# v made once per token and placed by DMA, biases inside the projections, and fewer small VectorE steps, in a fused transformer kernel on one core

## What was changed

The normed x sums to zero over its 128 features, so with the last column of a weight subtracted from the others the last feature is not needed; its row of the transposed x is set to one, and that row of the weight holds the bias. v is made once per token with two products of 128 columns, copied flat into v_s, and sixteen transfers on the sync queue place its rows twice into v_win, whose layout changes. The output store, two turns later in the sync engine's order than the loads, comes after them. The root is seven steps in place of nine (one of third order, one Newton step, with a factor that goes into the scale of the scores), the shift of the softmax is split once per tile of 16 in place of twice per 8, the scale of the full attention's scores lies in its weights, and five one-element memsets per sequence are left out. The orders of all engines are new; of those only the sync engine's is shown.

```diff
-    A_SCALE = float(HD) ** -0.5
+    A_SCALE = float(HD) ** -0.5 / ROOT_LIFT ** 2
...
+        w_z = sb("w_z", [P, 3, D])
...
-        v_win = sb("v_win", [P, V_RING, NW, HP, 2, VW])
+        v_s = sb("v_s", [P, TILES, D])
+        v_win = sb("v_win", [P, V_RING, NW, 2, VW, HP])
...
+            for i, w in enumerate((bq, bk, bv)):
+                sp.dma_start(w_z[:, i, D - 1:D], bass.AP(w.tensor, w.offset, [[1, P], [1, 1]])).then_inc(w_loads, 16)
...
+            def place_v(T):
+                T.wait(done["v_evac"], LAG_A1)
+                T.wait(done["pv"], LAG_A1 + V_RING, 2 * TILES)
+                q = T.seq(LAG_A1)
+                if q == 0:
+                    sp.wait_ge(zeroed, 2)
+                for e in range(2):
+                    rows = v_win[WIN * e:WIN * e + WIN, q % V_RING, :, e, 0:HD, :].rearrange("p w d h -> p w (d h)")
+                    for j in range(NJ):
+                        own = v_s[QD * j:QD * j + QD, :, e * D // 2:e * D // 2 + D // 2]
+                        sp.dma_start(rows[QD:, j::NJ], own).then_inc(done["v_placed"], 16)
+                        n = TILES if j + 1 < NJ else TILES - 1
+                        sp.dma_start(rows[0:QD, j + 1::NJ], own[:, 0:n]).then_inc(done["v_placed"], 16)
...
-                if T.on(LAG_A1): load_x(T)
-                if T1.on(LAG_F[1]): store(T1)
+                if TE.on(LAG_A1): load_x(TE)
+                if T.on(LAG_A1): place_v(T)
+                if T2.on(LAG_F[1]): store(T2)
...
-                copy(a_xt[:, QD:], ps_m[:, 0:L]).then_inc(done["a_xt"], 1)
+                copy(a_xt[0:D - 1, QD:], ps_m[0:D - 1, 0:L]).then_inc(done["a_xt"], 1)
...
-                T.wait(done["pv"], LAG_A1 + V_RING, 2 * TILES)
-                for j in range(2):
-                    q = slice(WIN * j, WIN * j + WIN)
-                    z = copy(v_win[q, T.seq(LAG_A1) % V_RING, :, :, j, 0:HD], ps_m[q, :].rearrange("p (w h d) -> p w h d", w=NW, h=HP))
-                z.then_inc(done["v_evac"], 1)
+                if T.seq(LAG_A1):
+                    act.wait_ge(done["v_placed"], V_PARTS * T.seq(LAG_A1))
+                copy(v_s[:].rearrange("p i d -> p (i d)"), ps_m[:, 0:L]).then_inc(done["v_evac"], 1)
...
-                dve.memset(scratch[:], 0.0)
...
+            dve.memset(a_xt[96:P], 1.0)
...
+                for i in range(3):
+                    z = dve.tensor_scalar(w_z[:, i, 0:D - 1], w_raw[:, i, 0:D - 1], w_raw[:, i, D - 1:D], None, ALU.subtract)
...
-            def smax_part1(T, i, b):
-                T.wait(done["s_shift"], LAG_A2 + 1, 2 * TILES, 2 * i + b + 1)
-                T.wait(done["mx"], LAG_A2, 2 * TILES, 2 * i + b + 1)
-                dve.tensor_copy(mx1[:, i, b * 8:b * 8 + 8], mx[:, i, b * 8:b * 8 + 8]).then_inc(done["mx1"], 1)
-            def smax_part2(T, i, b):
-                T.wait(done["mx1"], LAG_A2, 2 * TILES, 2 * i + b + 1)
-                dve.tensor_tensor(mx2[:, i, b * 8:b * 8 + 8], mx[:, i, b * 8:b * 8 + 8], mx1[:, i, b * 8:b * 8 + 8],
-                                  ALU.subtract).then_inc(done["mx2"], 1)
+            def smax_part1(T, i):
+                T.wait(done["s_shift"], LAG_A2 + 1, 2 * TILES, 2 * i + 2)
+                T.wait(done["mx"], LAG_A2, 2 * TILES, 2 * i + 2)
+                dve.tensor_copy(mx1[:, i], mx[:, i]).then_inc(done["mx1"], 1)
+            def smax_part2(T, i):
+                T.wait(done["mx1"], LAG_A2, TILES, i + 1)
+                dve.tensor_tensor(mx2[:, i], mx[:, i], mx1[:, i], ALU.subtract).then_inc(done["mx2"], 1)
...
-            def newton_a(T, j):
+            def root_a(T, j):
...
-            def newton_b(T, j):
+            def root_b(T, j):
                 a1_step(T, f"a{j}")
-                dve.scalar_tensor_tensor(rs_b[:], rs_a[:], -0.5, ms_x[:], ALU.mult, ALU.mult).then_inc(done["a1_vec"], 1)
-            def newton_y(T, j):
-                a1_step(T, f"b{j}")
-                dve.scalar_tensor_tensor(rs_y[:, j + 1], rs_b[:], 1.5, rs_y[:, j], ALU.add, ALU.mult
+                dve.scalar_tensor_tensor(rs_b[:], rs_a[:], (1.0, -0.5 / ROOT_LIFT ** 2)[j], ms_x[:], ALU.mult, ALU.mult
+                                         ).then_inc(done["a1_vec"], 1)
+            def root_c(T):
+                a1_step(T, "b0")
+                dve.scalar_tensor_tensor(rs_c[:], rs_b[:], -10.0 / 3.0, rs_b[:], ALU.add, ALU.mult
+                                         ).then_inc(done["a1_vec"], 1)
+            def root_y(T, j):
+                a1_step(T, ("c0", "b1")[j])
+                dve.scalar_tensor_tensor(rs_y[:, j + 1], (rs_c, rs_b)[j][:], (5.0, 1.5)[j], rs_y[:, j], ALU.add, ALU.mult
...
-            def b_max_scaled(T):
-                T.wait(done["b_vec"], LAG_B, len(B_STEPS), B_STEPS.index("nm") + 1)
-                T.wait(done["b_p"], LAG_B + 1, TILES)
-                dve.tensor_scalar(b_bias[:], b_nm[:], B_SCALE, None, ALU.mult).then_inc(done["b_bias"], 1)
...
-                    T.wait(done["v_evac"], LAG_A2)
+                    pe.wait_ge(done["v_placed"], V_PARTS * (T.seq(LAG_A2) + 1))
...
-                mm(ps_m[:], ones[:], bias_rows[:, 0:2 * D].unsqueeze(1).to_broadcast([P, TILES, 2 * D]), True, False)
                 for i in range(TILES):
-                    z = mm(ps_m[:, i * L:i * L + L], a_xt[:, QD + i * P:QD + i * P + P], wqk_t[:], False, True)
+                    z = mm(ps_m[:, i * L:i * L + L], a_xt[:, QD + i * P:QD + i * P + P], wqk_t[:])
...
-                for e in range(2):
-                    mm(ps_m[WIN * e:WIN * e + WIN, :], ones[:, 0:WIN],
-                       view(bias_rows[:], 2 * D + e * HD, (0, NW), (2 * HD, HP), (1, HD)), True, False)
-                for w in range(NW):
-                    for e in range(2):
-                        z = mm(ps_m[WIN * e:WIN * e + WIN, w * WIN:w * WIN + WIN],
-                               a_xt[:, QD * w:QD * w + WIN], view(wv_t[:], e * HD, (2 * HD, HP), (1, HD)), False, True)
+                for i in range(TILES):
+                    z = mm(ps_m[:, i * P:i * P + P], a_xt[:, QD + i * P:QD + i * P + P], wv_t[:])
```

More of the change, by code:

```diff
@@ L32 @@
 RSQRT_SEED = 0x5F3759DF
+ROOT_LIFT = 8.0 / 3.0
 FP4_BLOCK = 16
@@ L147, in build @@
         wd_t = sb("wd_t", [P, FC, D])
[L148 to L152, removed]
+        w_z = sb("w_z", [P, 3, D])
+        bias = sb("bias", [P, D])
+        bias_parts = sb("bias_parts", [P, 3, D], BF16)
+        bias_rest = sb("bias_rest", [P, 2, D])
+        bias_row = sb("bias_row", [P, 2, D], BF16)
+        bias_rows = sb("bias_rows", [P, D], BF16)
         ones = sb("ones", [P, P], BF16)
@@ L178, in build @@
         ms, ms_x = sb("ms", [P, NR]), sb("ms_x", [P, NR])
-        rs_y = sb("rs_y", [P, 4, NR])
+        rs_y = sb("rs_y", [P, 3, NR])
         rs_a = sb("rs_a", [P, NR])
         rs_b = sb("rs_b", [P, NR])
+        rs_c = sb("rs_c", [P, NR])
         qk_n = sb("qk_n", [P, TILES, 2, D])
-        v_win = sb("v_win", [P, V_RING, NW, HP, 2, VW])
+        v_s = sb("v_s", [P, TILES, D])
+        v_win = sb("v_win", [P, V_RING, NW, 2, VW, HP])
         q_t = sb("q_t", [P, L])
@@ L255, in build @@
             a_aggr a_ve a_rstd a_nb a_xn a_xt_ps a_xt qk_ps qk_clipped qk_sq a1_vec qk_n
-            v_ps v_evac qk_t_ps q_t k_st s_half s_ps mx mx1 mx2 s_shift p pt_ps pt pv a2_vec o_t_ps o_t a_out y1
-            b_vec b_aggr b_ve b_rstd b_nb b_xn b_xt_ps b_xt b_tv_ps b_tv b_s_ps b_bias b_p b_pt_ps b_pt b_out y3""".split()
+            v_ps v_evac v_placed qk_t_ps q_t k_st s_half s_ps mx mx1 mx2 s_shift p pt_ps pt pv a2_vec o_t_ps o_t a_out y1
+            b_vec b_aggr b_ve b_rstd b_nb b_xn b_xt_ps b_xt b_tv_ps b_tv b_s_ps b_p b_pt_ps b_pt b_out y3""".split()
         for c in range(2):
@@ L260, in build @@
                 h_inv f_hs f_hlift f_hr f_hq f_gate f_up f_tanh f_g f_h f_ht_ps f_ht f_down y_out""".split()]
-        A1_STEPS = "stats ms x y0 a0 b0 y1 a1 b1 y2 a2 b2 y3".split()
+        A1_STEPS = "stats ms x y0 a0 b0 c0 y1 a1 b1 y2".split()
         A2_STEPS = "o_rs o_n o_bad o_ok".split()
@@ L268, in build @@
         zeroed, ident_made, tri_made, win_made = (sem(n) for n in ("zeroed", "ident_made", "tri_made", "win_made"))
-        w_ps, w_evac, bw_ps, bw_evac, bias_made = (sem(n) for n in ("w_ps", "w_evac", "bw_ps", "bw_evac", "bias_made"))
+        w_centred, w_ps, w_evac, bw_ps, bw_evac, bias_made = (sem(n) for n in ("w_centred", "w_ps", "w_evac", "bw_ps", "bw_evac", "bias_made"))
         k_mask_made, ffn_scale, ffn_step = (sem(n) for n in ("k_mask_made", "ffn_scale", "ffn_step"))
@@ L278, in build @@
         block = ctx.enter_context(nc.Block())
-        N_ROWS, N_W, N_B, N_FFN = 16 * 6, 16 * 4, 16 * 3, 16 * (2 * FC + 1)
+        V_PARTS = 16 * 2 * 2 * NJ
+        N_ROWS, N_W, N_B, N_FFN = 16 * 3, 16 * 7, 16 * 3, 16 * (2 * FC + 1)
         @block.sync
@@ L285, in _ @@
             sp.dma_start(x_ln[:, 0], x_v[0]).then_inc(done["x_loaded_0"], 16)
-            rows = [(bias[:, 0, :], bq), (bias[:, 1, :], bk), (bias[:, 2, :], bv), (bias[:, 3, :], bo),
```

(172 more changed lines are left out.)

38 lines of the change are left out of this document (3 added, 35 removed).

## The program it belongs to

```python
def rmsnorm(x, w):
    x = jnp.clip(x, -10000.0, 10000.0)
    rms = jnp.sqrt(jnp.maximum(jnp.mean(x * x, axis=-1, keepdims=True), EPS) + EPS)
    return x / rms * w
...
q = rmsnorm(proj(wq_w, wq_b), qn_w)      # proj: x @ w.T + bias, split into heads
k = rmsnorm(proj(wk_w, wk_b), kn_w)
v = proj(wv_w, wv_b)
scores = jnp.where(allowed, einsum('bhqd,bhkd->bhqk', q, k) * scale, -inf)   # 0 <= i - j < 32
out = einsum('bhqk,bhkd->bhqd', softmax(scores), v)
return out @ wo_w.T + wo_b
...
x = x + attn_a(layernorm(x)); x = x + ffn(layernorm(x))
x = x + attn_b(layernorm(x)); x = x + ffn(layernorm(x))
```

## Baseline

| | before |
|---|---|
| median of three runs | 979.91 us (976.89 to 981.96) |
| profiled execution, its own time | 976.28 us |
| its span in the profile | 974.5 us |
| TensorE matmul busy | 850.4 us (87%) |
| TensorE weight load busy | 599.5 us (62%) |
| VectorE busy | 815.4 us (84%) |
| ScalarE busy | 666.2 us (68%) |
| GpSimd busy | 499.2 us (51%) |
| mean granted TensorE clock | 0.950 |

### Its profile

How to read it: one execution, slowest core, us unless ns; L and a number is a source line. 1 busy time by engine, 2 the same in 40 slices (tenths; PEclk the granted TensorE clock), 3 DMA queues, 4 the chain that set the end, 5 groups by cost and what they waited for, 6 DMA issues and landing times.

```text
span 974.5 us, 33128 instructions
## 1 busy us (share of the span) xinstructions
PE 850.4 (87%) x12145; PEld 599.5 (62%) x12145; DVE 815.4 (84%) x2875; ACT 666.2 (68%) x1516; POOL 499.2 (51%) x890
## 2 busy tenths in 40 slices
PE   2778999899999999999999999999899999987754
PEld 1445666666666666666666766666666666665542
DVE  6566799898999989998999989999889999988632
ACT  1556577777787777777777777777777777775431
POOL 3233356555555646655555545665555555655321
PEclk9889899999999999999999999999999999999765
DMA  2000000000000000000000000000000000000000
GB/s 79 2 7 2 2 12 13 3 13 13 14 13 13 13 13 12 4 13 13 13 14 12 13 13 13 3 13 13 12 13 14 12 13 13 5 4 7 7 6 11
DMA packets 20386, 11.79 MB, mean 12 GB/s; under 512 B 1600, under 2 KB 20224, under 8 KB 20224
## 3 DMA queue, kind: packets, MB, share of 16 engines
q1 hardware_dynamic: 19648, 9.40, 3.4%
q10 hardware_dynamic: 576, 0.26, 0.1%
HBM read 5.46 MB, written 4.19 MB: 10 GB/s over the span
## 4 chain that ended last, share of the span: by engine, by line
PE 49%; issue 16%; POOL 13%; DVE 8%; ACT 1%; POOLq 0%; DVEq 0%; ACTq 0%
PE ps_m L1077 10%; PE ps_s L1077 7%; PE ps_g L1077 7%; PE ps_u L1077 5%; PE ps_a L1077 4%; PE ps_x L1077 4%; PE ps_pt L1179 4%; POOL f_rstd L387 3%; PE ps_x L1237 3%; PE ps_u L1230 2%; POOL f_nb L389 2%; POOL f_hq L428 2%; POOL f_xq L412 2%; POOL f_xs L403 2%; DVE y_in L962 1%
## 5 line engine op out<-in xcount | busy, mean ns | idle before, releaser
L428 POOL TENSOR_TENSOR f_hq<-f_hr,h_short 128x352 f32<-128x352 f32 x128 | 101.7, 814 | 98.0 <-DVE f_hr L722 98.0
L420 POOL TENSOR_TENSOR f_hs<-f_h,h_inv 128x704 f32<-128x704 f32 x64 | 88.7, 1386 | 118.8 <-DVE h_inv L894 118.8
L1077 PE MATMUL ps_x<-wd_t,f_ht 128*128 128x128 f32 x768 | 120.2, 297 | 6.7 <-ACT f_ht L471 6.3
L1077 PEld LDWEIGHTS ps_x<-wd_t,f_ht 128*128 128x128 f32 x768 | 107.2, 207 | 23.7 <-ACT f_ht L471 17.4
L811 DVE TENSOR_REDUCE mx<-ps_s 128x8 f32<-128x512 f32 x128 | 87.9, 687 | 25.7 <-PE ps_s L1077 24.8
L1077 PE MATMUL ps_g<-wgu_t,f_xt 128*128 128x352 f32 x256 | 100.2, 474 | 1.3 <-DVE f_g L920 0.5
L1077 PE MATMUL ps_u<-wgu_t,f_xt 128*128 128x352 f32 x256 | 99.9, 472 | 0.6 <-issue 0.6
L537 ACT ACTIVATE f_hlift<-f_hs 128x704 bf16<-128x704 f32 x64 | 50.6, 791 | 71.1 <-POOL f_hs L420 71.1
L471 ACT ACTIVATE f_ht<-ps_x 128x384 f32<-128x384 f32 x128 | 62.9, 491 | 46.3 <-PE ps_x L1237 45.5
L1237 PE MATMUL ps_x<-ident,f_hq 128*128 128x128 f32 x384 | 68.5, 290 | 18.5 <-POOL f_hq L428 15.3
L471 ACT ACTIVATE v_win<-ps_m 64x512 f32<-64x512 f32 x64 | 40.5, 632 | 63.8 <-PE ps_m L1077 63.4
(11 more groups left out here) (173 smaller groups left out, 2270.5 us busy)
## 6 DMA issues: line engine op xcount, KB each, us to landing
x_ln<-in_L_attn_a_x_dram SPq DMA_DIRECT2D x32, 128.0 KB, 2.3
out_dram<-y_out SPq DMA_DIRECT2D x32, 128.0 KB, 1.8
ffn_raw<-in_L_ffn_w_down_dram SPq DMA_DIRECT2D x1, 176.0 KB, 4.4
ffn_raw<-in_L_ffn_w_gate_dram SPq DMA_DIRECT2D x2, 64.0 KB, 4.8
ffn_raw<-in_L_ffn_w_up_dram SPq DMA_DIRECT2D x2, 64.0 KB, 4.4
w_raw<-in_L_attn_a_wq_w_dram ACTq DMA_DIRECT2D x1, 64.0 KB, 2.2
w_raw<-in_L_attn_a_wk_w_dram ACTq DMA_DIRECT2D x1, 64.0 KB, 2.9
bias<-in_L_attn_a_wq_b_dram SPq DMA_DIRECT2D x1, 64.0 KB, 3.7
```

What stands on the lines that cost most here:

```text
L420: pool.tensor_tensor(f_hs[:, c].rearrange("p (b k) -> p b k", k=FP4_BLOCK), f_h[:, c].rearrange("p i (b k) -> p (i b) k", k=FP4_BLOCK), h_ ...
L428: pool.tensor_tensor(f_hq[:, c, i, 0:FF].rearrange("p (b k) -> p b k", k=FP4_BLOCK), f_hr[:, c, i * FF:i * FF + FF].rearrange("p (b k) -> ...
L1077: return pe.matmul(out, lhsT, rhs, start=start, stop=stop, skip_group_check=True)
```

## Forecast, written ahead of the run

TensorE was taken to set the pace in the steady stretch; 42 us off it, plus 9 of the wait, less about 10 for new order and waits, gave 980 - 41 = 939 us, between 912 and 966.

## On the chip

New time over old: 1.0908, so slower.

The change made the kernel slower: 1066.05 us (1064.27 to 1072.46) against 978.4 us (four runs of the kernel before), a ratio of 1.0908 with a 95% interval of 1.0843 to 1.0972. The forecast was 939 us.

A forecast was written before the change was run, and what follows sets the result against it.

The forecast's parts named there:

- TensorE sheds 42 us of products: On TensorE, small products of v and bias products go, two 128x128 products per sequence come: 62.3 - 19.9 = about 42 us.
- Half of the 19.0 us wait for the copy of v: TensorE idles 19.0 us before the transpose of a_xn; one flat copy of half the columns should return perhaps half.
- VectorE sheds 39 us and does not become the limit: On VectorE, subtractions, casts, root steps and a scaling go, 10 + 10 + 14 + 5 = 39 us; it falls about as far as TensorE.
- The sum, 42 + 9 - 10 = 41 us: For the path: 42 us of TensorE, plus 9 of the wait, less about 10; 980 - 41 = 939 us.
- The term for waits: About 10 us given back by the new order and the waits between the engines.
- The strongest way to the other side: Store behind sixteen transfers stops VectorE 2 us in each of 32 sequences, 64 us; about 1000 us; slower at 0.09.

## Review

### Why the prediction was wrong

The main cause of the slowdown is the place of the output store on the sync queue. The change issues it behind sixteen placing transfers that first wait for v; y_out has two buffers, so the last residual (the addition on VectorE that writes a result into y_out) waits for that store. VectorE waited 106.7 us for it in the profiled execution, and the idle time that this made on TensorE lowered its clock, which cost about 50 us more. With the store moved ahead of the transfers, one line, the kernel took 916.57 us in place of 1066.05.

Point by point:

- **TensorE sheds 42 us of products: held.** With the store issued ahead of the transfers, v's products take 20.7 us in place of 36.4 and the 25.9 us of bias products are gone: 41.6 us.
- **Half of the 19.0 us wait for the copy of v, before the transpose of the normed x, comes back: not shown at that place.** This wait fell to 2.5 us, and ScalarE's copy of v is now one flat pass of 0.39 us where two passes of 0.63 us stood. But in the new order TensorE waits just before it for another residual, 14.2 us where it was 1.4: the two together fell from 20.4 to 16.7 us. Over the whole span, with the store ahead, TensorE's idle time fell by 13.9 us (124.1 to 110.2).
- **VectorE sheds 39 us and does not become the limit: the steps held, the busy time did not.** The subtractions, casts, root steps and scaling that the forecast counted take 8.3 + 9.3 + 15.9 + 5.2 = 38.7 us less, and the durations of all VectorE instructions, added up, fell by 57.5 us (987.1 to 929.6). Busy time, which counts overlapping steps once, fell by 23.7 us (815.4 to 791.7), half of TensorE's 49.8. Short steps overlap their neighbours in the trace (in the slow kernel a cast from 493.04 us for 0.14, the next step from 493.09), so a step removed gives back less than its duration. With the store ahead VectorE is as busy as TensorE (139.28 and 138.84 of 150 us in the steady stretch); whether it sets the pace there was not tried.
- **The sum, 42 + 9 - 10 = 41 us, in which 10 us stood for what the new order and the waits between the engines give back: this step failed.** The term for waits was not 10 us but about 150 (916.57 to 1066.05): the wait for the store, which the sum left out, of 106.7 us on VectorE, and some 50 us of TensorE at the lower clock. With it the change adds 88 us; without it the change takes off 59.5 (976.05 to 916.57), more than 41. The profiled executions show where, as TensorE's busy time fell by 49.8 us (850.4 to 800.6), 8.2 more than the 41.6 of products, and its idle time by 13.9; a loss of 10 us does not show.
- **The strongest way to the other side, the store behind the transfers stopping VectorE, was the right mechanism, mis-sized; slower was given a chance of 0.09.** It was put at 2 us in each of 32 sequences, 64 us in all and 1000 us; the wait was 4.1 us in each of 26 turns, and the clock's share was not in it at all.

The rows to price it lay in the trace of the kernel before. An issue on the sync queue took 0.38 us (the output store) to 0.47 us (the load of x), so sixteen take 6 to 7.5 us; a store took 1.8 us to land. In one turn v's copy ended at 487.7 us and the last residual began at 493.5 (start, duration, what):

```profile
486.46 1.28 ACT L471 ACTIVATE v_win<-ps_m 64x512 f32<-64x512 f32 x2 [1.41 <-PE ps_m L1077]
493.47 0.28 DVE L939 TENSOR_TENSOR y_out<-ps_x,y_in 128x128 f32<-128x128 f32 x1
496.91 0.38 SPq L309 DMA_DIRECT2D out_dram<-y_out  x1
497.34 0.47 SPq L304 DMA_DIRECT2D x_ln<-in_L_attn_a_x_dram  x1
```

A store that starts 6 to 7.5 us after 487.7 and lands 1.8 us later, at 495.5 to 497, is late by 2 to 3.5 us even by those durations; the prediction gave its counter-case the lower end. The issues then measured 0.60 us each, 0.64 with the gaps, and the wait 4.1 us a turn in the new orders.

That the order on the queue suffices was shown on the old kernel: sixteen transfers that nothing reads, ahead of the store, with the load of x one turn earlier and the store one turn later in the sync engine's order as in the change, took it from 976.05 to 1226.05 us, with a wait of 7.1 us in each of 26 turns. That the wait through the buffers is the path was shown by a third buffer of y_out (923.98 us with the store still behind the transfers), and its dose by four of the sixteen transfers moved behind the store (951.83 us, wait 38.6 us). Each of these three is a single run; each differs from the kernel that it changes by over 10%, and the repeated runs of one kernel by 1% at most.

What is not settled: how the 59.5 us divide between the products, ScalarE's shorter copy, VectorE's steps and the new orders; the orders were not tried alone. Nor was the clock's share measured apart from the wait; it is read from TensorE's busy time for the same matmuls, 853.8 us against 800.6 with the store ahead, at mean granted clocks of 0.923 and 0.970.

### What to carry to other kernels

The sync queue issues in the order that is written for it, so a new wait on it becomes a wait of all that stands behind: here the store was held until sixteen transfers had waited for v and been issued, 11.2 us in one turn. Where work is put on a queue, list what follows on it, who needs that, and through how many buffers; then add up the issues, the landing, and the time at which the consumer comes. Here v was needed 22 us after its copy (485.65 to 508.0 us in one turn), so the transfers could wait; the store, ready 54.6 us before it was issued, could not, and belonged ahead of them. When a stall opens on the engine that sets the pace, count its clock as well as its wait: 4.1 us a turn cost about 2 us of clock besides (53.2 us in 26 turns), while 1.5 us a turn left the steady stretch at full clock.

### What the runs showed of the hardware

A transfer of 16 KB between two SBUF tiles, 64 rows of 256 bytes, held the sync queue 0.60 us at the median for its issue, a third of its 1.8 us to landing, and the sixteen of a turn, two of them of 8 KB, held it over 10 us. The Trainium skill (DMA: Bandwidth & Descriptors, Issuing engines are not separate DMA queues) says that the time on the sequencer to initiate a DMA is "usually small relative to the DMA itself"; for these transfers the trace does not agree. The store's own issue went from 0.38 us to 0.58 us where it follows the transfers directly; with the store ahead of them the load of x follows them directly, and its issue took 0.58 us in place of 0.47. Why was not tried.

The idle of about 4 us in each turn cost TensorE's clock (granted 0.65 and 0.78 in the six microseconds after it), whereas with a wait of 1.5 us a turn the steady stretch stayed at 1.00. The Trainium skill (TensorE: Matmul & The Clock Gate, HAM oscillation — how this bites in real kernels) tells of a loop whose waits for DMA make each block of matmuls start at the lower clock; the trace agrees: 53.2 us of busy time came back when the wait went.
